# Moving a weight-slice load behind the activation statistics, and feeding the output projection from a bf16 copy of its weight in DRAM

## The chip, the cores and the metric

One Trainium2 chip, all 8 cores, each running the same program on its own share of the data. The time is device microseconds of the slowest core. Nothing is exchanged between the cores; each reads and writes its own tensors in HBM.

## What is computed

A layer norm, a linear attention with a decay, a gated feed-forward branch with sign weights, and a residual. Cut to what matters:

```
xn = layernorm(x)                                  # x is (4, 2048, 2048)
Q = relu(xn @ Wq.T + bq) * decay ; K = relu(xn @ Wk.T + bk) * decay
V = xn @ Wv.T + bv
KV   = einsum('bhnd,bhne->bhde', K, V) ; Ksum = K.sum(n)
out  = einsum('bhnd,bhde->bhne', Q, KV) / (Q . Ksum + EPS)
s    = out @ Wo.T + bo
xn2  = layernorm(xn)
g    = silu(xn2 @ sign(weight).T * max|weight| * gamma + beta)
y    = x + s * g
```

## The kernel before, in words

A batch of 2048 tokens belongs to two cores. Each core owns 1024 tokens (the "own" half) for Q, the branch and the output, and computes K, V and the sum KV over all 2048 tokens itself, so it also reads the other core's half of x ("oth").

The program is written as five instruction streams, one for each engine, recorded by helper functions: `ve`, `gp`, `sc`, `te` for VectorE, GpSimd, ScalarE and TensorE, and `dma` (L164) and `wslice_dma` (L169) for transfers. Each stream runs in the order in which it is recorded. `wslice_dma` loads a column slice of a weight in four DMAs; on the "gpsimd" stream a DMA may convert f32 in DRAM to bf16 on its way. GpSimd's DMAs all go through one queue, q0 in the profile; those of SP and of ScalarE go through q1 and q10.

Before each instruction `waits` (L128) writes the waits for what it depends on. A dependency is a pair of a semaphore and a count. For the engines' own semaphores the count is taken as given. For those listed in DMA_SEMS the helper puts the semaphore's count so far in the recording in its place, whatever count the pair holds (L130 to L134):

```
for s, n in deps:
    if s in DMA_SEMS:
        n = P.cur(s)
```

The stages, in order:

1. Start. GpSimd loads the two bias rows (`d_bk` and `d_bv`, L270 and L271, both on semaphore "wx") and the K and V weight slices 0 and 1 (L301 and L302): each slice is 4 DMAs for WkB and 4 for WvB, of 128 x 4 x 512 elements. SP and ScalarE load the own half of x in f32, 16 pieces of 512 KB into two buffers xf (`emit_slab2`, L321). ScalarE casts each piece to xbf and squares it (xsq); VectorE adds up both sums; TensorE reduces them over the partitions (L380, L387).
2. `flush_half(0)` (L409) turns the sums into mean and deviation and sends two rows through DRAM (sr) to lhsT2. `emit_wsum` (L474) sums the weight slice's columns. Then GpSimd issues 16 DMAs for the other half of x (L539, xbf<-xoq), f32 to bf16.
3. K and V, for dt = 0 to 3, a slice of 512 columns each, and for each 16 token tiles tc. For a tile TensorE does 16 matmuls for K (L660) and one for the rank-2 correction by mean and bias (L665, which depends on `d_bk`), the same for V (L679, L684, on `d_bv`), and the KV products of the tile before (L639). ScalarE evicts both (L671, L690). In dt = 0, behind tiles 3 to 6, TensorE also reduces the statistics of the other half (`emit_oth_stats`, L551: squares on ScalarE L557, sums on VectorE L578 and GpSimd L581, L590 and L597 on TensorE). At the end of dt the slice dt + 2 is loaded (L710). For dt 0 and 1 `xn_build_tt` (L504) builds the normalized own half: a broadcast on TensorE (L214), then 32 operations on GpSimd (L517, L523). With dt = 2 GpSimd issues the first Q weights (L623 to L625, 12 DMAs, Wcol<-wqT).
4. A barrier over all engines and semaphores, Q (L788), a barrier, the attention products (L836 to L874), a barrier.
5. The branch. GpSimd loads three column slices of Wo (L886 to L888, 12 DMAs, WcolO<-woT), SP the slices of the sign weights in f32, one ahead (`load_ws`, L771, WsB<-wsT); ScalarE takes their sign (L893), VectorE their maximum (L896), TensorE multiplies (L904), 32 matmuls a slice. WsB has two buffers.
6. A barrier, 32 silu operations on ScalarE (L947), then the output projection, 16 steps of 32 matmuls (L962) with Wo slices in three buffers. VectorE forms the result (L969, L977, the latter with xres, loaded on ScalarE's queue), SP stores it (yT<-outF), GpSimd loads the slice three ahead (L987).

Of the kernel before, what the change touches and what calls it, by code (L numbers as in the profile page):

```python
# [8 lines left out]
BF16 = mybir.dt.bfloat16  # L9
# [34 lines left out]
def build_program(D=2048, TOWN=1024, DTILE=512, debug=False):  # L44
# [12 lines left out]
    ap = {}  # L57

    def dram(name, shape, dt=F32, kind="ExternalInput"):
        ap[name] = nc.dram_tensor(name, list(shape), dt, kind=kind).ap()  # L60
# [12 lines left out]
    dram("ident", (128, 128))  # L73
    dram("sr0", (2 * TOWN // 128, 128), F32, kind="Internal")
    dram("sr1", (2 * TOWN // 128, 128), F32, kind="Internal")
    dram("yT", (D, TOWN), kind="ExternalOutput")
    if debug:
        dram("d_sacc", (128, 4 * TC), kind="ExternalOutput")
# [11 lines left out]
    P = Emitter()  # L90
# [9 lines left out]
    with ExitStack() as es0:  # L100
# [27 lines left out]
        def waits(eng, deps):  # L128
            need = {}
# [3 lines that stand above are left out]
                if n > need.get(s, -1):  # L133
                    need[s] = n  # L134
            for s, n in need.items():
                W(eng, s, n)
# [27 lines left out]
        def dma(eng, out, in_, s_name, deps=()):  # L164
            waits(eng, deps)
            P.op(eng, lambda E, out=out, in_=in_: E.dma_start(out=out, in_=in_).then_inc(sem[s_name], 16))
            return (s_name, P.bump(s_name, 16))

        def wslice_dma(wname, dst, c0, width, s_name, deps=(), eng="gpsimd", nsplit=4):  # L169
            waits(eng, deps)  # L170
            last = None
            step = KC // nsplit
            for j in range(nsplit):
                src = ap[wname].rearrange("(kc p) c -> p kc c", p=128)[
                    :, j * step:(j + 1) * step, c0:c0 + width]
                d = dst[:, 0:KC * width].rearrange("p (kc c) -> p kc c", c=width)[
                    :, j * step:(j + 1) * step, :]
                P.op(eng, lambda E, d=d, src=src: E.dma_start(out=d, in_=src).then_inc(sem[s_name], 16))  # L178
                last = (s_name, P.bump(s_name, 16))
            return last  # L180
# [8 lines left out]
        def bank_dep(i):  # L189
            return [bank[i].prod] if bank[i].prod else []  # L190
# [69 lines left out]
        WkB = [e3(nc.sbuf_tensor(f"WkB{i}", [128, KC * DTILE], BF16)) for i in range(2)]  # L260
        WvB = [e3(nc.sbuf_tensor(f"WvB{i}", [128, KC * DTILE], BF16)) for i in range(2)]
        wkr = [Res(), Res()]
# [26 lines left out]
        ksem = ("wl0", "wl1")  # L289
        vsem = ("wl2", "wl3")  # L290
        dW = {}

        def load_kv_slices(dt):
            p = dt % 2
            dWk = wslice_dma("wkT", WkB[p], dt * DTILE, DTILE, ksem[p], deps=wkr[p].users)
            wkr[p].users = []
            dWv = wslice_dma("wvT", WvB[p], dt * DTILE, DTILE, vsem[p], deps=wvr[p].users)
            wvr[p].users = []
            dW[dt] = (dWk, dWv)

        load_kv_slices(0)  # L301
        load_kv_slices(1)  # L302

        wc_r = [Res(), Res(), Res()]
        qsem = ("qw0", "qw1", "qw2")
# [4 lines left out]
        def load_q(dq):  # L310
            b = dq % 3
            dWq[dq] = wslice_dma("wqT", Wcol[b], dq * 128, 128, qsem[b], deps=wc_r[b].users)
            wc_r[b].users = []
# [160 lines left out]
        def emit_wsum(dt, bkk, bkv):  # L474
            p = dt % 2
            c0 = dt * DTILE
            bank_take(bkk, deps=[dW[dt][0], d_ones])
            for kc in range(KC):
                dm_ = te(lambda E, kc=kc, p=p, bkk=bkk: E.matmul(  # L479
                    out=pb[bkk][0:1, 0:DTILE], lhsT=onescol[:, :],  # L480
                    rhs=WkB[p][:, kc * DTILE:(kc + 1) * DTILE],
                    start=(kc == 0), stop=(kc == KC - 1)), inc=(kc == KC - 1))
            bank_prod(bkk, dm_)
            wkr[p].users.append(dm_)
            dE = ve(lambda E, bkk=bkk, c0=c0: E.tensor_copy(  # L485
                out=krhs2[0:1, c0:c0 + DTILE], in_=pb[bkk][0:1, 0:DTILE]),
                deps=bank_dep(bkk))
            bank_use(bkk, dE)
            dKR[dt] = dE
            bank_take(bkv, deps=[dW[dt][1], d_ones])  # L490
            for kc in range(KC):
                dm2 = te(lambda E, kc=kc, p=p, bkv=bkv: E.matmul(
                    out=pb[bkv][0:1, 0:DTILE], lhsT=onescol[:, :],
                    rhs=WvB[p][:, kc * DTILE:(kc + 1) * DTILE],
                    start=(kc == 0), stop=(kc == KC - 1)), inc=(kc == KC - 1))
            bank_prod(bkv, dm2)
            wvr[p].users.append(dm2)
            dE2 = ve(lambda E, bkv=bkv, c0=c0: E.tensor_copy(
                out=vrhs2[0:1, c0:c0 + DTILE], in_=pb[bkv][0:1, 0:DTILE]),
                deps=bank_dep(bkv))  # L500
            bank_use(bkv, dE2)
            dVR[dt] = dE2
# [28 lines left out]
        flush_half(0)  # L531
        emit_wsum(0, 2, 3)

        d_xoth = {}
        d_own_done = ("ac", P.cur("ac"))
        for q in range(NQ):
            for pl in range(TC // 2):
                blk = (q * (TOWN // 256) + pl) * KCq * 128
# [7 lines left out]
                    deps=([d_own_done] if q == 0 and pl == 0 else []))  # L546
# [66 lines left out]
                    last_evac[1] = dEs  # L613


        for dt in range(NDT):
            if dt == 1:
                es_sl.close()
# [3 lines left out]
            if dt == min(2, NDT - 1):  # L622
                load_q(0)  # L623
                load_q(1)
                load_q(2)  # L625
            p = dt % 2
            c0 = dt * DTILE
            kvb = [4 + i for i in range(HPD)]
# [22 lines left out]
            for tc in range(2 * TC):  # L651
# [7 lines left out]
                for kc in range(KC):  # L659
# [8 lines left out]
                    deps=[d_bk, fl[0], dKR[dt]])  # L668
# [5 lines left out]
                    deps=kt_r[kbuf].users + bank_dep(kb) + [fl[1]])  # L674
# [3 lines left out]
                for kc in range(KC):  # L678
# [8 lines left out]
                    deps=[d_bv, fl[0], dVR[dt]])  # L687
# [6 lines left out]
                    deps=vx_r[vbuf].users + bank_dep(vb) + [fl[2]])  # L694
# [14 lines left out]
            if dt + 2 < NDT:  # L709
                load_kv_slices(dt + 2)  # L710
# [4 lines left out]
            for i in range(HPD):  # L715
# [3 lines left out]
                    deps=bank_dep(kvb[i]))  # L719
# [3 lines left out]
        if debug:  # L723
# [27 lines left out]
        WcolO = [es7a.enter_context(nc.sbuf_tensor(f"WcolO{i}", [128, KC * 128], BF16))  # L751
                 for i in range(3)]
        wo_r = [Res(), Res(), Res()]
        osem = ("ow0", "ow1", "ow2")
        dWo = {}

        def load_wo(do):
            b = do % 3
            dWo[do] = wslice_dma("woT", WcolO[b], do * 128, 128, osem[b], deps=wo_r[b].users)
            wo_r[b].users = []  # L760

        es6 = ExitStack()
# [19 lines left out]
        for dq in range(KC):  # L782
            b = dq % 3
# [16 lines left out]
            if dq + 3 < KC:  # L800
# [12 lines left out]
                 deps=[("dv", P.cur("dv"))])  # L813
# [16 lines left out]
        for tc in range(TC):  # L830
# [24 lines left out]
            for h in range(H):  # L855
# [5 lines left out]
                    deps=ot_r[ob].users + [dZ])  # L861
# [22 lines left out]
                                                 side="right"))  # L884

        load_wo(0)  # L886
        load_wo(1)
        load_wo(2)  # L888
        for do in range(KC):
            if do + 1 < KC:  # L890
# [3 lines left out]
                     deps=sgr[pw].users + [dWs[do]])  # L894
# [5 lines left out]
            for tt in range(NTT):  # L900
                bi = (do * NTT + tt) % 4
                bank_take(bi, deps=[dSg, d_xn2, d_xn2v])
                for kc in range(KC):
# [17 lines left out]
                deps=bank_dep(6))  # L921
# [8 lines left out]
                 deps=bank_dep(7))  # L930
# [21 lines left out]
        for do in range(KC):  # L952
# [5 lines left out]
            for tt in range(NTT):  # L958
                bi = (do * NTT + tt) % 4
                bank_take(bi, deps=[dWo[do]])  # L960
                for kc in range(KC):
# [12 lines left out]
                    deps=of_r[buf].users + [dsil[(do, tt)]] + bank_dep(bi))  # L974
# [120 lines left out]
```

## Time and profile before

| | |
|---|---|
| median of 3 runs | 1323.84 us (1322.86 to 1352.89) |
| the profiled execution's own time | 1320.12 us |
| its span, slowest core | 1318.6 us (cores: 1308.3 to 1318.6) |
| mean granted TensorE clock of that core | 0.904 |
| TensorE matmul busy | 971.2 us, 74% of the span |
| VectorE, ScalarE, GpSimd busy | 309.3, 256.9, 278.9 us |
| HBM read, written | 109.22 MB, 8.40 MB |

The span runs from the first to the last instruction of the slowest core. All rows are of that core. In the views a time that opens a row is the start, in us from the start of the span. "POOL" is GpSimd, "DVE" VectorE, "ACT" ScalarE, "PE" TensorE, and a q behind the name is the engine's part that issues DMAs.

### The profile page before, as it was taken

The numbers are of one execution on the slowest core, as the hardware profiler recorded it, in microseconds if no ns is written. First come the engines' busy times: TensorE is split into PE (matmuls) and PEld (weight loads), VectorE is DVE, ScalarE is ACT, GpSimd is POOL, SyncE is SP. The second block draws the span as 40 slices with busy tenths as digits, with TensorE's granted clock in tenths as the row PEclk, the third lists the DMA queues.
The fourth block names the chain that finished last, engine by engine and source line by source line (L and its number), as shares of the span: only waits on it lengthen the run. The fifth ranks groups of instructions, "written<-read, shape, count | busy, mean of one in ns | idle before, by whom it ended". The sixth has DMA issues, their size and how long they took to land.

```text
span 1318.6 us, 15648 instructions; the slowest of 8 cores (1308.3 to 1318.6 us)
## 1 busy us (share of the span) xinstructions
PE 971.2 (74%) x4433; PEld 426.1 (32%) x4433; DVE 309.3 (23%) x609; ACT 256.9 (19%) x391; POOL 278.9 (21%) x330
## 2 busy tenths in 40 slices
PE   0001093433998999999999999999734479985998
PEld 0001031111443444344444444444322224432443
DVE  0344402221002000100000000400276635541443
ACT  1222211111111111011111111112222322227000
POOL 4000033333004800285000000344260020001341
PEclk9999996666998999999999999999855589997999
DMA  9933090000009000625000000688000094524998
GB/s 153 176 75 95 16 118 11 1 0 1 1 1 128 0 1 1 85 44 48 0 1 0 1 0 1 81 80 78 4 1 1 1 170 133 160 65 66 236 218 199
DMA packets 141296, 80.87 MB, mean 61 GB/s; under 512 B 71408, under 2 KB 137120, under 8 KB 141216
## 3 DMA queue, kind: packets, MB, share of 16 engines
q0 software_dynamic: 93120, 37.78, 25.6%
q1 hardware_dynamic: 41568, 29.51, 7.6%
q10 hardware_dynamic: 6528, 12.58, 3.0%
q8 instruction: 42, 0.69, 0.2%
q14 instruction: 38, 0.31, 0.1%
HBM read 109.22 MB, written 8.40 MB: 89 GB/s over the span
## 4 chain that ended last, share of the span: by engine, by line
PE 66%; DVE 9%; DMA 7%; ACT 6%; issue 5%; POOL 3%; DVEq 1%; SPq 1%; ACTq 0%; POOLq 0%
PE pb L660 18%; PE pb L679 17%; PE pb L788 9%; PE pb L962 7%; PE pb L904 7%; DMA xf<-xq 6%; DVE otile L858 3%; POOL s L581 3%; ACT gRaw L947 2%; DMA WsB<-wsT 2%; PE pb L684 2%; PE pb L665 2%; DVE s L371 1%; PE pb L639 1%; ACT xsq L557 1%
## 5 line engine op out<-in xcount | busy, mean ns | idle before, releaser
L660 PE MATMUL pb<-WkB,xbf 128*128 128x512 bf16 x1024 | 243.1, 393 | 0.1
L679 PE MATMUL pb<-WvB,xbf 128*128 128x512 bf16 x1024 | 232.1, 380 | 0.0
L660 PEld LDWEIGHTS pb<-WkB,xbf 128*128 128x128 bf16 x1024 | 99.9, 100 | 119.8 <-issue 20.8
L679 PEld LDWEIGHTS pb<-WvB,xbf 128*128 128x128 bf16 x1024 | 94.9, 98 | 120.3 <-issue 14.5
L962 PE MATMUL pb<-outT,WcolO 128*128 128x512 bf16 x512 | 116.0, 391 | 16.4 <-DVE outF L969 13.9
L904 PE MATMUL pb<-xn2T,SgB 128*128 128x512 bf16 x512 | 113.0, 383 | 10.7 <-ACT SgB L893 10.7
L380 PE MATMUL pb<-onescf,s 128*128 128x1 f32 x16 | 4.5, 348 | 151.4 <-DVE s L368 150.7
L788 PE MATMUL pb<-xn_own,Wcol 128*128 128x512 bf16 x512 | 112.4, 383 | 2.1 <-DVE KVbf L717 2.1
L178 POOL DMA_DIRECT2D WcolO<-woT x64 | 47.6, 768 | 271.6 <-ACT gRaw L947 128.0
L178 POOL DMA_DIRECT2D Wcol<-wqT x64 | 47.6, 769 | 270.5 <-PE pb L788 270.5
L671 ACT ACTIVATE Ktile<-pb,grd 128x512 bf16<-128x512 f32 x64 | 44.0, 687 | 298.3 <-PE pb L665 275.5
L690 ACT ACTIVATE Vext<-pb,gr 128x512 bf16<-128x512 f32 x64 | 44.2, 691 | 204.1 <-PE pb L684 204.1
L485 DVE CAST krhs<-pb 1x512 bf16<-1x512 f32 x4 | 2.7, 678 | 339.9 <-PE pb L479 339.9
L962 PEld LDWEIGHTS pb<-outT,WcolO 128*128 128x128 bf16 x512 | 51.2, 100 | 80.8 <-issue 24.1
L904 PEld LDWEIGHTS pb<-xn2T,SgB 128*128 128x128 bf16 x512 | 50.3, 99 | 73.2 <-issue 14.8
L866 PE MATMUL pb<-identb,otile 128*128 128x128 bf16 x128 | 33.9, 265 | 53.1 <-DVE otile L858 50.3
L788 PEld LDWEIGHTS pb<-xn_own,Wcol 128*128 128x128 bf16 x512 | 50.4, 99 | 63.7 <-issue 4.5
L597 PE MATMUL pb<-onescf,s 128*128 128x1 f32 x16 | 4.5, 348 | 72.9 <-POOL s L581 71.8
L380 PEld LDWEIGHTS pb<-onescf,s 128*128 128x128 f32 x16 | 4.0, 311 | 151.7 <-issue 151.7
L858 DVE TENSOR_SCALAR otile<-pb,stok 128x128 bf16<-128x128 f32 x128 | 44.9, 351 | 23.4 <-DVE otile L858 12.2
L871 ACT CAST outT<-pb 128x128 bf16<-128x128 f32 x128 | 34.1, 266 | 80.4 <-PE pb L866 79.8
L893 ACT ACTIVATE SgB<-WsB 128x2048 bf16<-128x2048 f32 x16 | 30.6, 1911 | 83.4 <-DMA WsB<-wsT 81.9
(103 smaller groups left out, 768.3 us busy)
## 6 DMA issues: line engine op xcount, KB each, us to landing
WsB<-wsT SPq DMA_DIRECT2D x64, 256.0 KB, 4.0
WkB<-wkT POOLq DMA_DIRECT2D x16, 512.0 KB, 14.5
WvB<-wvT POOLq DMA_DIRECT2D x16, 512.0 KB, 24.0
Wcol<-wqT POOLq DMA_DIRECT2D x64, 128.0 KB, 3.7
WcolO<-woT POOLq DMA_DIRECT2D x64, 128.0 KB, 8.5
xres<-xT ACTq DMA_DIRECT2D x16, 512.0 KB, 7.8
yT<-outF SPq DMA_DIRECT2D x16, 512.0 KB, 7.6
xf<-xq SPq DMA_DIRECT2D x8, 512.0 KB, 7.0
```

Of the source, the lines that this page charges most:

```text
L178: P.op(eng, lambda E, d=d, src=src: E.dma_start(out=d, in_=src).then_inc(sem[s_name], 16))
L581: d2 = gp(lambda E, k2=k2: E.tensor_tensor(out=s2[:, :], in0=s2[:, :], in1=xsq[:, k2 * 256:(k2 + 1) * 256], op=ALU.add), deps=[dQ, d2])
L660: te(lambda E, kc=kc, kb=kb, tc=tc, p=p: E.matmul(out=pb[kb][:, 0:DTILE], lhsT=xbf[:, kc * SEQ + tc * 128:kc * SEQ + tc * 128 + 128], rhs= ...
L671: dEK = sc(lambda E, kb=kb, kbuf=kbuf, tc=tc: E.activation(out=Ktile[kbuf][:, :], in_=pb[kb][:, 0:DTILE], func=AF.Relu, scale=grd[:, tc:tc ...
L679: te(lambda E, kc=kc, vb=vb, tc=tc, p=p: E.matmul(out=pb[vb][:, 0:DTILE], lhsT=xbf[:, kc * SEQ + tc * 128:kc * SEQ + tc * 128 + 128], rhs= ...
L690: dEV = sc(lambda E, vb=vb, vbuf=vbuf, tc=tc: E.activation(out=Vext[vbuf][:, :].rearrange("p (h c) -> p h c", c=129)[:, :, 0:128], in_=pb[ ...
L788: dP = te(lambda E, kc=kc, bi=bi, b=b, tt=tt: E.matmul(out=pb[bi][:, 0:NT], lhsT=Wcol[b][:, kc * 128:(kc + 1) * 128], rhs=xn_own[:, kc * T ...
L858: dO = ve(lambda E, bi=bi, col=col, h=h, ob=ob: E.tensor_scalar(out=otile[ob][:, :], in0=pb[bi][:, col:col + 128], scalar1=stok[:, h:h + 1 ...
L866: dT = te(lambda E, ob=ob, tb=tb: E.matmul(out=pb[tb][:, 0:128], lhsT=otile[ob][:, :], rhs=identb[:, :], start=True, stop=True))
L871: dC = sc(lambda E, h=h, tb=tb, tloc=tloc: E.copy(out=outT[:, h * TOWN + tloc:h * TOWN + tloc + 128], in_=pb[tb][:, 0:128]), deps=bank_dep ...
L904: dP = te(lambda E, kc=kc, bi=bi, tt=tt, pw=pw: E.matmul(out=pb[bi][:, 0:NT], lhsT=SgB[pw][:, kc * 128:(kc + 1) * 128], rhs=xn2T[:, kc * T ...
L962: dP = te(lambda E, kc=kc, bi=bi, b3=b3, tt=tt: E.matmul(out=pb[bi][:, 0:NT], lhsT=WcolO[b3][:, kc * 128:(kc + 1) * 128], rhs=outT[:, kc * ...
```

## The change

Three edits:

- The loads of K and V slice 1 (8 DMAs) move in the GpSimd stream from the start to a place behind `flush_half(0)` and `emit_wsum(0, 2, 3)`, ahead of the 16 loads of the other half of x. Their first DMA waits for the ScalarE work that is recorded by then (`d_own_done`).
- A new internal DRAM tensor woTb in bf16. With dt = 2, behind the 12 Q loads, GpSimd issues 8 DMAs that copy woT (f32) to woTb, DRAM to DRAM, 256 rows of 2048 columns each, on semaphore "wx".
- `load_wo` takes its slices from woTb, on SP's stream and queue in place of GpSimd's, and depends on the copy (`d_woc`).

```
@@
+    dram("woTb", (D, D), BF16, kind="Internal")
@@
-        def load_kv_slices(dt):
+        def load_kv_slices(dt, extra=()):
             p = dt % 2
-            dWk = wslice_dma("wkT", WkB[p], dt * DTILE, DTILE, ksem[p], deps=wkr[p].users)
+            dWk = wslice_dma("wkT", WkB[p], dt * DTILE, DTILE, ksem[p],
+                             deps=wkr[p].users + list(extra))
...
         load_kv_slices(0)
-        load_kv_slices(1)
@@
         flush_half(0)
         emit_wsum(0, 2, 3)
+        d_own_done = ("ac", P.cur("ac"))
+        load_kv_slices(1, extra=[d_own_done])
         d_xoth = {}
-        d_own_done = ("ac", P.cur("ac"))
         for q in range(NQ):
@@
+        d_woc = None
         for dt in range(NDT):
...
                 load_q(2)
+                for j in range(8):
+                    rb = (D // 8) * j
+                    d_woc = dma("gpsimd", ap["woTb"][rb:rb + D // 8, :],
+                                ap["woT"][rb:rb + D // 8, :], "wx")
@@
-            dWo[do] = wslice_dma("woT", WcolO[b], do * 128, 128, osem[b], deps=wo_r[b].users)
+            dWo[do] = wslice_dma("woTb", WcolO[b], do * 128, 128, osem[b],
+                                 deps=wo_r[b].users + [d_woc], eng="sync")
```

The lines of the changed kernel stand 1 to 8 further down (L660 is L667, L665 is L672).

The order on GpSimd (POOL) from the first weight loads to the first statistics operation of the other half, before; xoq is the other half of x:

```order
L178 DMA WkB<-wkT 128x4x512 x4
L178 DMA WvB<-wvT 128x4x512 x4
L178 DMA WkB<-wkT 128x4x512 x4
L178 DMA WvB<-wvT 128x4x512 x4
L166 DMA lhsT<-sr 1x8x128 [waits sa]
L166 DMA lhsT<-sr 1x8x128
L166 DMA xbf<-xoq 128x4x256 [waits ac]
L166 DMA xbf<-xoq 128x4x256 x15
L574 CAST s<-xsq 128x256 [waits ac,pe]
```

The same place, changed:

```order
L179 DMA WkB<-wkT 128x4x512 x4
L179 DMA WvB<-wvT 128x4x512 x4
L167 DMA lhsT<-sr 1x8x128 [waits sa]
L167 DMA lhsT<-sr 1x8x128
L179 DMA WkB<-wkT 128x4x512 [waits ac]
L179 DMA WkB<-wkT 128x4x512 x3
L179 DMA WvB<-wvT 128x4x512 x4
L167 DMA xbf<-xoq 128x4x256 [waits ac]
L167 DMA xbf<-xoq 128x4x256 x15
L576 CAST s<-xsq 128x256 [waits ac,pe]
```

The second set of WkB and WvB loads has moved from ahead of the two lhsT rows to between them and the 16 loads of the other half.

GpSimd at the end of dt = 1 and the start of dt = 2, changed (before, the row of woTb is not there and all else is the same):

```order
L518 TENSOR_TENSOR xn_own<-xbf,Mb 128x512 [waits dv,ac,gp]
L524 TENSOR_TENSOR xn_own<-xn_own,R1b 128x512 [waits dv,gp]
L179 DMA Wcol<-wqT 128x4x128 x12
L167 DMA woTb<-woT 32x16384 x8
L179 DMA Wcol<-wqT 128x4x128 [waits ld,lt0,lt1,lx0,wx,wl0,wl1,wl2,wl3,gx0,gx1,qw0,qw1,qw2,sa,sb,pe,dv,ac,gp]
```

The copy stands behind the last of the 32 operations of `xn_build_tt(1)` and the 12 Q loads.

SP from the first sign-weight slice on, changed (before, SP has the WsB rows alone; the 12 WcolO loads stood on GpSimd):

```order
L179 DMA WsB<-wsT 128x4x128 x3
L179 DMA WcolO<-woTb 128x4x128 [waits ld,lt0,lt1,lx0,lw0,wx,wl0,wl1,wl2,wl3,gx0,gx1,qw0,qw1,qw2,sa,sb,pe,dv,ac,gp]
L179 DMA WcolO<-woTb 128x4x128 x3
L179 DMA WcolO<-woTb 128x4x128 [waits wx]
L179 DMA WcolO<-woTb 128x4x128 x3
L179 DMA WcolO<-woTb 128x4x128 [waits wx]
L179 DMA WcolO<-woTb 128x4x128 x3
L179 DMA WsB<-wsT 128x4x128 x4
L179 DMA WsB<-wsT 128x4x128 [waits ac,dv]
```

The 12 Wo loads now stand ahead of the second sign-weight slice, and in the last stage each slice of Wo stands behind a store of yT.

## Rows read from the trace of the kernel before

**Rows 1.** The page: share of the chain that ended last, by engine.
```profile
PE 66%; DVE 9%; DMA 7%; ACT 6%; issue 5%; POOL 3%; DVEq 1%; SPq 1%; ACTq 0%; POOLq 0%
```

**Rows 2.** The chain that ended last: start us, us, what. The first 130 us.
```profile
33.17 13.23 DMA xf<-xq
...
64.11 9.79 DMA xf<-xq
...
126.89 5.16 DMA xf<-xq
```

**Rows 3.** Stretches of the start: us, busy PE, PEld, DVE, ACT, POOL, PEclk, DMA share, GB/s.
```profile
0.00:20.00 20.00, 0.00 (x0) 0.00 (x0) 0.63 (x6) 2.26 (x3) 13.29 (x22) 1.00 0.84 123
20.00:40.00 20.00, 0.00 (x0) 0.00 (x0) 0.29 (x1) 2.37 (x3) 0.00 (x0) 1.00 1.12 188
```

**Rows 4.** Timeline, 165 to 228 us: start, us, engine, line, operation [idle before].
```profile
168.52 11.90 POOL L166 DMA_DIRECT2D xbf<-xoq  x16
...
201.33 0.29 DVE L571 CAST s<-xbf 128x256 f32<-128x256 bf16 x1 [26.70 <-DMA xbf<-xoq]
...
206.25 1.06 ACT L557 ACTIVATE xsq<-xbf 128x1024 bf16<-128x1024 bf16 x1
...
225.89 0.56 PE L597 MATMUL pb<-onescf,s 128*128 128x1 f32 x2 [13.84 <-POOL s L581]
```

**Rows 5.** Stretches after dt 0, columns as in rows 3: slice 2 is loading alone.
```profile
400.00:412.00 12.00, 8.97 (x39) 3.62 (x40) 2.05 (x3) 0.27 (x1) 3.09 (x5) 0.95 1.14 153
412.00:425.00 13.00, 13.00 (x44) 4.44 (x44) 5.22 (x6) 1.38 (x2) 6.83 (x7) 0.78 1.17 171
425.00:440.00 15.00, 15.00 (x74) 6.32 (x72) 0.00 (x0) 2.73 (x4) 13.06 (x12) 1.00 0.02 4
```

**Rows 6.** Line L178 (weight loads) between 395 and 412 us: issues and landing.
```profile
L178 POOL DMA_DIRECT2D WkB<-wkT x4: 760/768/789, 396.1 to 398.3; - x4
L178 POOL DMA_DIRECT2D WvB<-wvT x4: 745/765/780, 399.9 to 402.1; - x4
...
DMA to landing us min/median/max: 7.6/17.0/24.5
```

**Rows 7.** Timeline, 557 to 603 us, around the start of dt = 2.
```profile
562.58 0.38 PE L665 MATMUL pb<-krhs,lhsT 2*128 2x512 bf16 x1
...
602.96 8.95 POOL L178 DMA_DIRECT2D Wcol<-wqT  x12
```

**Rows 8.** Stretches of dt = 2, columns as in rows 3.
```profile
603.00:618.00 15.00, 15.00 (x74) 6.46 (x72) 0.00 (x0) 2.63 (x4) 8.91 (x13) 1.00 1.19 106
618.00:630.00 12.00, 12.00 (x57) 4.96 (x55) 0.00 (x0) 2.07 (x3) 0.00 (x0) 1.00 0.00 0
```

**Rows 9.** The chain, K groups around the wait at 205 to 227 us.
```profile
197.62 3.45 PE pb L660 x16
...
227.69 6.33 PE pb L660 x16
```

**Rows 10.** Timeline, the start of the branch, 1057 to 1089 us.
```profile
1057.08 8.98 POOL L178 DMA_DIRECT2D WcolO<-woT  x12 [79.66 <-DVE xn2T L822]
...
1059.00 8.93 PE L904 MATMUL pb<-xn2T,SgB 128*128 128x512 bf16 x32 [4.13 <-ACT SgB L893]
...
1071.46 7.07 PE L904 MATMUL pb<-xn2T,SgB 128*128 128x512 bf16 x32 [3.54 <-ACT SgB L893]
...
1088.65 21.53 PE L904 MATMUL pb<-xn2T,SgB 128*128 128x512 bf16 x99 [1.16 <-ACT SgB L893]
```

**Rows 11.** Line L178 between 1056 and 1180 us: SP's issues.
```profile
L178 SPq DMA_DIRECT2D WsB<-wsT x60: 367/505/2966, 1056.6 to 1162.7; - x60
```

**Rows 12.** Timeline, the start of the output projection.
```profile
1194.11 2.96 POOL L178 DMA_DIRECT2D WcolO<-woT  x4 [128.05 <-ACT gRaw L947]
...
1217.80 27.43 PE L962 MATMUL pb<-outT,WcolO 128*128 128x512 bf16 x114 [13.87 <-DVE outF L969]
1218.32 21.70 SPq L166 DMA_DIRECT2D yT<-outF  x5
```

## The prediction

> **What bounds the kernel now.** I read the chain of waits by engine first [rows 1]. TensorE holds 66% of it, and DMA 7%, most of that in the first 130 us, where ScalarE waits for the pieces of x. So an edit counts where TensorE waits, or at the start, where the x loads are the chain. Then I read, place by place, what ends last.
>
> At the start the chain runs through xf<-xq. The piece issued at 33.17 takes 13.23 us and the one at 64.11 takes 9.79, where one issued at 126.89 takes 5.16 [rows 2]. In between lie the 16 weight DMAs of slices 0 and 1, which keep the DMA engines full (share 0.84, then 1.12 [rows 3]).
>
> Around 205 us TensorE waits 13.84 us for GpSimd's sums of the other half of x. That chain of ScalarE and GpSimd begins with the square at 206.25. VectorE had waited 26.70 us for the 16 transfers of the other half, until 201.33, since the wait counts all 16; they were issued from 168.52 on [rows 4]. So those transfers had 4.9 us of slack, no more.
>
> At dt = 2 TensorE is full. The first L665 runs at 562.58, while GpSimd is still busy with xn_own and issues the Q loads only at 602.96 [rows 7]. The branch and the output projection wait little for Wo: their waits come from the sign weights, and from xres and silu.
>
> **Part 1: slice 1 moves.** Two effects of opposite sign.
>
> Gain at the start. Slice 0 stands ahead of slice 1 in the queue in both kernels, so nothing changes until slice 0 is through. The stretches to 40 us moved 123 GB/s x 20 us + 188 x 20 = 6.2 MB [rows 3]; slice 0 is 4.2 MB as written (8 x 512 KB), and four x pieces are 2.1 MB. So slice 0 is through at about 39 us, and of the two slow pieces the one at 33.17 is helped for its second half only: 5 us. The one at 64.11 loses all contention: 9.79 - 5.16 = 4.6, say 5. Together -10 us (bounds -7 and -14, the latter if the first is helped in full: 8 + 5).
>
> Loss at the other half's transfers. The 8 weight DMAs now stand ahead of them in the same queue. The same 8 DMAs for slice 2, alone, are issued from 396.1 on and the DMA engines go idle at 425 [rows 5, 6]: 29 us. The 16 transfers took 201.3 - 168.5 = 33 us. Now they land at 168.5 + 29 + 33 = 230.5. The squares need them and start there, not at 206.25: +24 us. Nothing absorbs it: the chain from the first square to L597, 19.6 us, stays as it is, TensorE is in order and stands behind it, and the three later rounds hang on TensorE's own progress. Bounds +20 and +28 (4 us either way for the latency counted twice, or a slower mix). Part 1 comes to +14. The weights of slice 1 are needed only at 400 us, so their own delay costs nothing.
>
> **Part 2: the copy.** Its 8 DMAs signal on "wx". The bias rows d_bk and d_bv are on "wx" too, and L665 and L684 depend on these. The helper `waits` puts the semaphore's count at recording time in place of the pair's. When dt = 0 and 1 are recorded that is 2 x 16 = 32; when dt = 2 is recorded the copy's 8 DMAs are already in, so it is 32 + 8 x 16 = 160. The first L665 of dt = 2 therefore waits until the whole copy has landed. Behind it on TensorE stands everything: V, KV, all of dt = 2 and 3, Q. ScalarE and VectorE wait with it. The order shows the same "waits wx" in both kernels; only the count differs.
>
> When does the copy land? GpSimd issues it behind the 12 Q loads. Those fill the DMA engines until 618, and then these are idle [rows 8]. The copy reads 16.8 MB and writes 8.4 MB. The trace shows no DRAM-to-DRAM transfer, so I bound it. Slice 2 read 8.4 MB, converted it and wrote to SBUF, in 29 us [rows 5, 6]. If reading sets the pace, the copy takes twice that less one latency, 56 us. If it is the traffic on HBM, writes included, it is three times as much, 84 us; at the better stretch of rows 5 (171 GB/s written is 342 read) 25.2 MB take 74. All eight cores copy at once, so I lean to the traffic and take 74, with bounds 54 and 105 (the upper one for writes that cost twice a read: 33.6 MB at 320). TensorE goes on at 618 + 74 + 1 = 693, against 562.6: +130 us (bounds +109 and +161).
>
> The Trainium skill, "DMA: Bandwidth & Descriptors", section "Where 436 GB/s comes from", gives about 358 GB/s of HBM for each core. The 342 of rows 5 agrees with it. By the page 25.2 MB would take an estimated 70 us, and the sum would be 4 us less.
>
> After such a wait the clock is low. After the wait at 205 us a K group took 6.33 us in place of 3.45 [rows 9]: +3 (bounds +1, +5) for the V group behind the wait.
>
> **Part 3: Wo from the copy, on SP.** In the branch 12 Wo loads now stand in SP's queue ahead of the second sign slice. Before, they ran beside it on another queue, and that already cost: the first slice's matmuls end at 1067.9, two more at 7.07 us each would bring the fourth to 1082.1, and it begins at 1088.65 [rows 10]; 6.6 us are there to win. Against this SP needs 12 x 0.5 = 6 us to issue them (up to 3.0 for one when the queue backs up [rows 11]), and 12 loads of the same number of runs took 15 us for Wq [rows 8]. If the bf16 ones take half, the second slice comes as before and the next ones early: -3. If they take 15, it comes about 6 us late. I take -3, bounds -6 and +7.
>
> In the output projection the load for slice 3 was issued at 1194.11; on SP it stands behind the first store of yT, at 1218.32 [rows 12]. TensorE resumes at 1217.8 with half a slice (3.5 us) and then wants slice 3, at 1221.3. Issued at about 1219 behind a 512 KB store (5.2 us for such a transfer [rows 2]), it lands near 1226: +5, bounds 0 and +10. Later slices have two slices of time, 14 us, and are hidden. Part 3: +2.
>
> **Sum.** -10 + 24 + 130 + 3 + 2 = +149 us on the profiled execution's 1320.1: 1469 us. That execution lies 3.7 us under the median of the three runs, which changes nothing here. All lower bounds together give 1320 - 14 + 20 + 109 + 1 - 6 = 1430, all upper ones 1320 - 7 + 28 + 161 + 5 + 17 = 1524.
>
> **Rivals.**
>
> A, the copy at reading pace. The engines convert at the rate of slice 2 and HBM is no limit: 56 in place of 74, so 1451 us. For it: in rows 3 x pieces beside weights came to about the same read rate as the weights alone. Against it: the writes must go somewhere.
>
> B, the copy far slower. DRAM to DRAM with conversion uses the engines half as well, 148 us: the wait grows by 74, 1543 us. For it: nothing in the trace shows this kind of transfer, and its pieces are of another shape (32 x 16384). Against it: rows 8 show even 256-byte runs at share 1.19.
>
> C, the small runs on SP. Wo is now read in runs of 256 bytes where it was 512, and every sign slice waits behind 12 such loads. The branch then starts 7 us late and the last stage waits 10: 17 in place of 2, 1484 us. The Trainium skill, "DMA: Bandwidth & Descriptors", section "Specifications", asks for at least 512 bytes for the full rate. No row here shows reads that short; rows 8 show writes of 256 bytes.
>
> D, the other side: no wait at L665. Place: the first L665 of dt = 2. If its wait is met by the two bias rows (32), the copy runs under 200 us of matmuls that need no DMA, its price is 0, and the kernel comes to 1320 - 10 + 24 + 2 = 1336, 1.2% slower, which is no change within 2%. The point that decides is the count in that one wait; the helper's text speaks against it. Even then part 1 loses more than it wins, so none of the cases is faster.
>
> **How the numbers follow.** Forecast 0.52, A 0.22, B 0.10, C 0.13, D 0.03. The range 1430 to 1515 holds the forecast with its bounds, A and C; outside are B, D and the outermost corner, under 2 in 10. A measurement of this kernel can tell about 2% from no change. Every case but D is slower by over 8%: slower 0.97, within 2% 0.02, faster 0.01.
>
> **What would show it.** In the changed profile: TensorE idle for some 130 us at the first L672 (the old L665) of dt = 2, released by the DMA woTb<-woT; GpSimd's woTb issues right behind the 12 Q loads; DMA share near 1 for 74 us with TensorE at rest. L571's wait (L573 now) ends near 230 - 10 = 220 us, and the wait before L597 is longer by about 24. The x piece of the second round lands in 5 us. A pause of some 5 us before slice 3 of the projection. I am wrong if TensorE goes through dt = 2 without a pause, if the pause is under 109 or over 161 us, or if the other half's transfers land before the fourth tile is done.

## The result and the profile after

The changed kernel takes 1477.1 us, the kernel before 1323.3: ratio 1.1165, 95% interval 1.1143 to 1.1187. It is slower by 154 us. Some executions of either kernel fall into a second, slower state with a lower granted clock; the times measured are medians of the others, while the expectations below start from 1479, the median of all ten. The profiled execution took 1476.05 us, where 1469 was predicted, with a span of 1474.5; before, 1320.12 and 1318.6.

The first view to read is who waited for whom; columns: engine, line, what it waited for, us in total, times, longest. The changed kernel:

```profile
ACT Ktile L678 <- PE pb L672: 387.8, 61, 150.9
...
PE pb L672 <- DMA woTb<-woT: 131.3, 1, 131.3
```

One wait, once, of 131.3 us, on TensorE, at the first K correction of dt = 2, and the DMA that ends it is the copy of Wo. ScalarE's longest wait (150.9) is the same pause seen from behind. The chain that ended last does not name the copy. For the same stretch it says:

```profile
569.45 5.52 PE pb L667 x16
574.96 130.96 another core or an unknown queue
705.92 0.35 issue
706.27 0.58 PE pb L672
```

No core waits for another here. "Unknown queue" is a gap in that view, and the waits view closes it. The timeline around it answers to [rows 7]; the issues of the copy stand right behind the Q loads, and the V group behind the pause takes 5.15 us, where without a pause such a group takes 3.63:

```profile
569.38 5.59 PE L667 MATMUL pb<-WkB,xbf 128*128 128x512 bf16 x16
...
615.46 8.95 POOL L179 DMA_DIRECT2D Wcol<-wqT  x12
624.31 4.08 POOL L167 DMA_DIRECT2D woTb<-woT  x8
706.27 0.58 PE L672 MATMUL pb<-krhs,lhsT 2*128 2x512 bf16 x1 [131.31 <-DMA woTb<-woT]
706.79 5.15 PE L686 MATMUL pb<-WvB,xbf 128*128 128x512 bf16 x16
```

The stretches show the DMA engines full and all five engines at rest (columns as in rows 3), with TensorE's clock granted at 0.50, its 1.2 GHz level. They answer to [rows 8]:

```profile
632.00:706.00 74.00, 0.00 (x0) 0.00 (x0) 0.00 (x0) 0.00 (x0) 0.00 (x0) 0.50 0.96 111
706.00:712.00 6.00, 5.73 (x18) 2.04 (x18) 0.00 (x0) 0.69 (x1) 0.00 (x0) 0.67 0.00 0
```

At the start, the chain's x loads (the answer to [rows 2]) and the timeline of the other half's transfers (to [rows 4]):

```profile
34.48 9.13 DMA xf<-xq
62.35 5.10 DMA xf<-xq
```

```profile
156.59 0.35 SPq L167 DMA_DIRECT2D sr<-tacc  x1
...
159.56 3.02 POOL L179 DMA_DIRECT2D WkB<-wkT  x4
...
165.47 11.92 POOL L167 DMA_DIRECT2D xbf<-xoq  x16
218.58 1.06 ACT L559 ACTIVATE xsq<-xbf 128x1024 bf16<-128x1024 bf16 x1 [20.98 <-DMA xbf<-xoq]
...
238.41 0.56 PE L599 MATMUL pb<-onescf,s 128*128 128x1 f32 x2 [7.85 <-POOL s L583]
```

ScalarE, which before came to the first square without a wait, now waits 20.98 us for the transfers. And the end, branch and projection (answers to [rows 10] and [rows 12]):

```profile
1201.32 7.45 SPq L179 DMA_DIRECT2D WcolO<-woTb  x12
...
1203.66 9.32 PE L912 MATMUL pb<-xn2T,SgB 128*128 128x512 bf16 x32 [4.13 <-ACT SgB L901]
...
1220.51 24.75 PE L912 MATMUL pb<-xn2T,SgB 128*128 128x512 bf16 x103 [7.53 <-ACT SgB L901]
```

```profile
1332.05 20.33 PE L970 MATMUL pb<-outT,WcolO 128*128 128x512 bf16 x80 [2.52 <-issue]
1366.27 6.48 PE L970 MATMUL pb<-outT,WcolO 128*128 128x512 bf16 x16 [13.88 <-DVE outF L977]
1377.49 92.32 PE L970 MATMUL pb<-outT,WcolO 128*128 128x512 bf16 x416 [4.75 <-DMA WcolO<-woTb]
```

To cut the 155.9 us into places I set the same milestones of the two timelines side by side. Those of the kernel before that were not shown yet:

```profile
165.56 0.34 SPq L166 DMA_DIRECT2D sr<-tacc  x1
...
557.09 5.56 PE L660 MATMUL pb<-WkB,xbf 128*128 128x512 bf16 x16
...
825.93 112.35 PE L788 MATMUL pb<-xn_own,Wcol 128*128 128x512 bf16 x512 [2.12 <-DVE KVbf L717]
...
1184.01 19.92 PE L962 MATMUL pb<-outT,WcolO 128*128 128x512 bf16 x80 [2.52 <-issue]
```

The one of the changed kernel:

```profile
971.32 110.67 PE L796 MATMUL pb<-xn_own,Wcol 128*128 128x512 bf16 x512 [2.19 <-DVE KVbf L724]
```

| milestone | before | after | later by | this stretch |
|---|---|---|---|---|
| statistics of the own half stored (sr<-tacc) | 165.56 | 156.59 | -9.0 | -9.0 |
| first reduction of the other half (L597, L599) | 225.89 | 238.41 | 12.5 | +21.5 |
| dt = 2 begins (L660, L667) | 557.09 | 569.38 | 12.3 | -0.2 |
| its first K correction (L665, L672) | 562.58 | 706.27 | 143.7 | +131.4 |
| Q begins | 825.93 | 971.32 | 145.4 | +1.7 |
| branch begins | 1059.00 | 1203.66 | 144.7 | -0.7 |
| projection begins | 1184.01 | 1332.05 | 148.0 | +3.4 |
| end of the span | 1318.6 | 1474.5 | 155.9 | +7.9 |

### The profile page after: what moved, and what is told of

It reads as the page before. It is cut to its first block, busy times and chain, and to the rows that moved or that the text cites. A ratio compares the mean times of both kernels' runs of the same rounds, so it can differ in the third digit from the quotient of the medians.

```text
span 1474.5 us, 15673 instructions; the slowest of 8 cores (1461.3 to 1474.5 us)
## 1 busy us (share of the span) xinstructions
PE 977.7 (66%) x4433; PEld 427.7 (29%) x4433; DVE 311.1 (21%) x609; ACT 256.9 (17%) x391; POOL 235.5 (16%) x274
## 4 chain that ended last, share of the span: by engine, by line
PE 58%; another core or an unknown queue 9%; DMA 8%; DVE 8%; ACT 5%; issue 5%; POOL 4%; SPq 1%; DVEq 1%; ACTq 0%; POOLq 0%
PE pb L667 15%; PE pb L686 15%; PE pb L796 8%; PE pb L912 7%; PE pb L970 6%; DMA xf<-xq 4%; DMA xbf<-xoq 3%; POOL s L583 3%; DVE otile L866 2%; ACT gRaw L955 2%; DVE s L372 1%; PE pb L672 1%; PE pb L691 1%; PE pb L646 1%
## 5 line engine op out<-in xcount | busy, mean ns | idle before, releaser
L667 PE MATMUL pb<-WkB,xbf 128*128 128x512 bf16 x1024 | 243.0, 392 | 0.1
L667 PEld LDWEIGHTS pb<-WkB,xbf 128*128 128x128 bf16 x1024 | 99.9, 100 | 119.7 <-issue 20.7
L970 PE MATMUL pb<-outT,WcolO 128*128 128x512 bf16 x512 | 119.1, 398 | 21.2 <-DVE outF L977 13.9
L672 PE MATMUL pb<-krhs,lhsT 2*128 2x512 bf16 x64 | 24.8, 387 | 131.3 <-DMA woTb<-woT 131.3
L672 PEld LDWEIGHTS pb<-krhs,lhsT 2*128 2x128 bf16 x64 | 5.8, 90 | 158.5 <-issue 158.5
L599 PE MATMUL pb<-onescf,s 128*128 128x1 f32 x16 | 4.5, 347 | 66.8 <-POOL s L583 65.8
L901 ACT ACTIVATE SgB<-WsB 128x2048 bf16<-128x2048 f32 x16 | 30.6, 1910 | 86.3 <-DMA WsB<-wsT 77.9
```

The source lines that it names most:

```text
L667: te(lambda E, kc=kc, kb=kb, tc=tc, p=p: E.matmul(out=pb[kb][:, 0:DTILE], lhsT=xbf[:, kc * SEQ + tc * 128:kc * SEQ + tc * 128 + 128], rhs= ...
L672: dPK = te(lambda E, kb=kb, c0=c0, tc=tc: E.matmul(out=pb[kb][:, 0:DTILE], lhsT=lhsT2[:, tc * 128:(tc + 1) * 128], rhs=krhs2[:, c0:c0 + DT ...
L970: dP = te(lambda E, kc=kc, bi=bi, b3=b3, tt=tt: E.matmul(out=pb[bi][:, 0:NT], lhsT=WcolO[b3][:, kc * 128:(kc + 1) * 128], rhs=outT[:, kc * ...
```

## The experiments

Each says from which kernel it starts. Ratios are against the kernel before, run on the same chip. A difference from the changed kernel can be taken from the medians or from the ratios; the two disagree by up to 4 us, and both are given where it matters.

**1. The copy on a semaphore of its own.**

```
-                                ap["woT"][rb:rb + D // 8, :], "wx")
+                                ap["woT"][rb:rb + D // 8, :], "wl4")
```

> The changed kernel with one word altered: the 8 copy DMAs signal on wl4, a semaphore that nothing else uses, in place of wx. Theory (the wait at the first K correction of dt = 2 is there only because the helper raises the bias rows' count to that of the copy): the 131.3 us wait goes, and with it 1.5 us of slow clock behind it, so 1479 - 133 = 1346 us, ratio to before 1.017. Rival 1 (the copy's traffic holds dt = 2 up in another way, or the bias rows are not the cause): still over 1400. Rival 2 (the copy is only moved in the way of the Q weights or the barrier behind dt = 3): between 1346 and 1400, with a new wait at the Q projection.

Measured: 1340.73 us, ratio 1.0121 (1.008 to 1.0161). The view of line L672 has no DMA among its releasers:

```profile
L672 PE MATMUL pb<-krhs,lhsT x64: 384/384/385, 172.3 to 834.2; 2*128 2x512 bf16 x64
its engine sat idle before it (us, times) until:
  issue: 27.1, 64
```

The copy still takes place, now beneath TensorE's full work (columns as in rows 3):

```profile
640.00:700.00 60.00, 60.00 (x286) 25.32 (x285) 0.00 (x0) 10.32 (x15) 0.00 (x0) 1.00 1.01 112
```

The copy runs at 112 GB/s as written, as before at 111, with TensorE busy 60.00 of 60 us. So the wait was one of bookkeeping alone. Both rivals fall. One word is worth 136 us by the medians and 138 by the ratios, 3 to 5 more than expected.

**2. Slice 1 back at the start.** The changed kernel with `load_kv_slices(1)` behind `load_kv_slices(0)` again.

```
         load_kv_slices(0)
+        load_kv_slices(1)
...
-        load_kv_slices(1, extra=[d_own_done])
```

> The changed kernel with the load of K and V slice 1 put back to the start; the copy and the Wo loads stay as changed. Theory (part 1 loses 21.5 us at the other half's transfers and wins 9 at the start, net 12.5): 1479 - 12.5 = 1466.5 us, ratio 1.108; the first reduction L599's successor stands near 226 us again and the x piece of the second round takes about 10 us. Rival (part 1 is neutral, the gap between the profiles up to dt = 2 is chance between cores): 1479.

Measured: 1465.99 us, ratio 1.1053 (1.1002 to 1.1105); faster than the changed kernel by 11 us (medians) or 15 (ratios), and the reduction is back at its old place:

```profile
224.82 0.56 PE L599 MATMUL pb<-onescf,s 128*128 128x1 f32 x2 [13.84 <-POOL s L583]
```

**3. The move of slice 1 alone,** in the kernel before, the same lines the other way, without the extra wait on ScalarE.

```
         load_kv_slices(0)
-        load_kv_slices(1)
...
         emit_wsum(0, 2, 3)
+        load_kv_slices(1)
```

> The kernel before with only the move of K and V slice 1 to ahead of the other half's loads. Theory: +12.5 us on 1323.4, so 1336, ratio 1.009. Rival (the gain of 9 us at the start and the loss are of the same size, or the loss is absorbed by later tiles): 1323 or less, ratio at most 1.000.

Measured: 1334.8 us, ratio 1.0085 (1.0063 to 1.0108), +11 us. Experiments 2 and 3 take the move away from one kernel and add it to the other. They agree with each other and with the 12.3 us of the milestones to within 3 us.

**4. Slice 1 behind the other half's loads,** in the kernel before: removed from the start, and after the loop of the 16 transfers

```
+        load_kv_slices(1)
         for sg in range(TC, 2 * TC):
```

> The kernel before with the load of K and V slice 1 moved behind the 16 loads of the other half instead of ahead of them. Theory (the loss comes only from slice 1 standing ahead of those loads in the queue, the gain only from clearing the start): the 9 us of the start stay and nothing is lost, 1323.4 - 9 = 1314.4 us, ratio 0.993. Rival (slice 1 disturbs dt = 0 wherever it stands near it, through GpSimd's issue time or through the rows of mean and deviation): 1323 or more.

Measured: 1316.28 us, ratio 0.994 (0.9921 to 0.996). The transfers are there before ScalarE is free:

```profile
159.76 11.90 POOL L166 DMA_DIRECT2D xbf<-xoq  x16
171.52 3.10 POOL L178 DMA_DIRECT2D WkB<-wkT  x4
...
195.68 0.29 DVE L571 CAST s<-xbf 128x256 f32<-128x256 bf16 x1 [29.04 <-DMA xbf<-xoq]
...
198.25 1.06 ACT L557 ACTIVATE xsq<-xbf 128x1024 bf16<-128x1024 bf16 x1
```

The gain stays (the measured 0.6% is 8 us of the 9 expected) and the loss is gone. The change's idea for the start was sound; it put the load 16 DMAs too early.

**5. Wo from the copy, on GpSimd's queue,** in the changed kernel.

```
-                                 deps=wo_r[b].users + [d_woc], eng="sync")
+                                 deps=wo_r[b].users + [d_woc])
```

> The changed kernel with the Wo slices loaded from the bf16 copy, but on GpSimd's queue as before, so that neither the sign weights nor the yT stores share a queue with them. Theory (SP's queue is what costs 3.4 us in the branch and the 4.75 us wait plus slow matmuls behind it in the projection, some 11 us against before): about 11 us faster than the changed kernel, 1468 us, ratio 1.109, or 1465 if the smaller reads also free the sign weights' loads. Rival (the 256-byte runs of the bf16 copy are what costs): no gain, 1479.

Measured: 1461.95 us, ratio 1.1032 (1.0991 to 1.1073): faster than the changed kernel by 15 us (medians) or 18 (ratios), more than the 11 to 14 expected. The branch runs without a pause, and the projection is as before:

```profile
1207.42 112.19 PE L912 MATMUL pb<-xn2T,SgB 128*128 128x512 bf16 x512 [4.13 <-ACT SgB L901]
...
1358.92 95.97 PE L970 MATMUL pb<-outT,WcolO 128*128 128x512 bf16 x432 [14.02 <-DVE outF L977]
```

The branch takes 111.8 us from the start of its first matmul to that of its last, where before it took 119.2 and in the changed kernel 122.6. So what was lost hangs on the move to SP. It doesn't clear the short runs, though, since the DMA view shows that the same slice in DRAM is moved in other packets on the other queue. A stretch of 60 us in the projection, about 4.5 MB of Wo as written in each; the share is that of the 16 DMA engines' time:

| kernel | window, us | Wo loads | queue: packets | share |
|---|---|---|---|---|
| before | 1240 to 1300 | f32 to bf16, GpSimd | q0: 18172 | 85.1% |
| changed | 1400 to 1460 | bf16, SP | q1: 19952, 1230 or so of them yT | 54.6%, less 18.5% for yT: 36% |
| experiment 5 | 1380 to 1440 | bf16, GpSimd | q0: 1632 | 29.0% |

On SP's queue Wo moves in packets of under 512 bytes, on GpSimd's in packets of 2.7 KB on average. The 18.5% for yT is what q1 takes in experiment 5, where it carries yT alone. The short packets take 36% where the long ones take 29%, so they cost something, but little. For the first 12 loads I estimate it from the same view: 7.0 us of all 16 engines on SP (1.10 MB take 63.3% of the 7.7 us from 1201.3 on, for 1.57 MB in all) against 4.5 in this run (13.4% of 33.5 us). Of the 7.53 us before slice 2 in the changed kernel up to 2.5 can be theirs.

**6. The copy made, but not used.** The changed kernel, with `load_wo` as in the kernel before (woT, f32, GpSimd).

> The control of the f32 copy and the remainder of part 3: the changed kernel, the bf16 copy as it is but not read by anyone, Wo from woT in f32 on GpSimd as before. Wait at dt = 2: 131 us in every theory. Time: 1320.1 + 12.5 + 131 + 1.5 = 1465 us for the profiled execution if the tail of the changed kernel (some 11 us from the branch on) is all owed to the Wo loads on SP; 1476 if it comes from elsewhere.

One execution: 1469.67 us, wait 133.8 us. Less 2.5 for the longer wait that is 1467, 2 us over the one value and 9 under the other. So most of the tail is owed to the Wo loads on SP. Beside experiment 5 it prices the loads from the bf16 copy against those from f32, both on GpSimd's queue: 8.5 us in the branch (120.3 against 111.8) and 2.0 in the projection (131.5 against 129.5). A single execution, so to a few us only.

**7. The copy in f32.** As 6, but woTb is an f32 tensor that nobody reads.

```
-    dram("woTb", (D, D), BF16, kind="Internal")
+    dram("woTb", (D, D), F32, kind="Internal")
```

> Measures the copy. The changed kernel, but the copy writes f32 to a scratch tensor nobody reads (16.8 MB read, 16.8 MB written), and Wo is loaded from woT in f32 on GpSimd as before. The wait at the first K correction of dt = 2 shows when it lands; with the bf16 copy the transfer took about 75.6 us (630.5 to 706). If HBM traffic sets its pace (25.2 MB in 75.6 us, 333 GB/s): 33.6 MB take 101 us, and the wait is 157 us. If the read side sets it: the same 75.6 and 131 us. If the conversion sets it: less than 75.6 us, a wait of about 105 us (the rate of 8.4 MB of reads in 27 us).

One execution, 1497.31 us. The wait and the stretch:

```profile
732.42 0.58 PE L672 MATMUL pb<-krhs,lhsT 2*128 2x512 bf16 x1 [159.14 <-DMA woTb<-woT]
```

```profile
630.00:732.00 102.00, 0.00 (x0) 0.00 (x0) 0.00 (x0) 0.00 (x0) 0.00 (x0) 0.50 0.95 161
```

159.1 us, against 157 by traffic, 131 by reads and 105 by conversion. The reads are the same as in 6 and there is no conversion, yet the wait is 25 us longer. I let each copy begin 15 us after the first Q load is issued, when the Q loads are through [rows 8]. Then 33.6 MB took 103 us (629 to 732), 326 GB/s. The bf16 copy's 25.2 MB took 75.6 us in the changed kernel (333 GB/s) and 77.9 in experiment 6 (323). So the pace goes by bytes read plus bytes written. That this is a limit of HBM is argued, not shown: a limit on the sum inside the DMA engines was not tried apart. Such a one would have to let through the 342 GB/s of reads and 171 of writes to SBUF of [rows 5].

**8. The second sign slice first.** The changed kernel with `load_ws(1)` ahead of `load_wo(0)` to `load_wo(2)`.

```
+        load_ws(1)
         load_wo(0)
...
-            if do + 1 < KC:
+            if do + 1 < KC and do > 0:
```

> The changed kernel with one reordering in SP's stream: the second sign-weight slice is issued ahead of the first 12 Wo loads, not behind them. The L912 matmuls took 122.6 us from first to last start in the changed kernel, 119.2 before, 111.8 with Wo on GpSimd's queue. Theory (the branch loses to the Wo loads standing ahead of the second slice in one queue): the wait of 7.5 us before the second slice goes and the branch takes 111 to 115 us, 1479 - 9 = 1470 us. Rival (SP's 12 issues and the third slice behind them only shift the wait by one slice): 118 us or more, 1475 or more.

Measured: 1471.2 us, ratio 1.1128 (1.109 to 1.1167), 5 to 6 us faster than the changed kernel. But the branch took 119.4 us, not 111 to 115:

```profile
1204.27 16.44 PE L913 MATMUL pb<-xn2T,SgB 128*128 128x512 bf16 x64 [4.13 <-ACT SgB L902]
...
1224.72 99.33 PE L913 MATMUL pb<-xn2T,SgB 128*128 128x512 bf16 x448 [4.02 <-ACT SgB L902]
```

The second slice follows without a pause; the third, now behind the 12 Wo loads, makes one of 4.0 us. The rival is right in the branch: the wait has moved by one slice. The theory is nearer in the time, but the profiled execution (1473.41 us) is only 2.6 us faster than that of the changed kernel, and the branch accounts for 3.2. Where the medians' further 3 us come from is open.

**9. Only the later Wo slices on GpSimd.** The changed kernel; slices 3 to 15 go through GpSimd's queue (with semaphores wl0 to wl2), the first three stay on SP.

```
+            late = do >= 3
-            dWo[do] = wslice_dma("woTb", WcolO[b], do * 128, 128, osem[b],
-                                 deps=wo_r[b].users + [d_woc], eng="sync")
+            dWo[do] = wslice_dma("woTb", WcolO[b], do * 128, 128,
+                                 ("wl0", "wl1", "wl2")[b] if late else osem[b],
+                                 deps=wo_r[b].users + [d_woc],
+                                 eng="gpsimd" if late else "sync")
```

> The changed kernel with the first three Wo slices on SP as changed and the 13 later ones on GpSimd's queue. Theory (in the projection it is the yT stores ahead of the Wo loads in SP's stream that cost): the projection from first to last L970 takes 129.5 us as before, not 137.4, so 1479 - 8 = 1471 us, with the branch still at 122.6. Rival (the projection is slowed by the 256-byte reads or by HBM traffic): 137, 1479.

Measured: 1471.3 us, ratio 1.1129 (1.1097 to 1.1161), 5 to 6 us faster where 8 were expected. After its usual 14 us pause the projection runs through:

```profile
1367.07 96.06 PE L973 MATMUL pb<-outT,WcolO 128*128 128x512 bf16 x432 [14.01 <-DVE outF L980]
```

The pause at slice 3 is gone, and the branch (first to last matmul 1204.2 to 1327.2) is as slow as in the changed kernel. So in the projection it is SP's stream that costs, where the load stands behind the store of yT. The changed kernel's trace says the same: SP issues slice 3 only at 1367.29, right behind the first store and 35 us after the projection's first matmul, where GpSimd before issued it 10 us after. The packets differ too, but these four loads landed 6.3 to 7.3 us after issue, and experiment 5's took 5.0, so at most some 2 us of the pause of 4.75 are theirs.

**10. All three mended:** the copy on its own semaphore, slice 1 behind the other half's loads, Wo from the copy on GpSimd's queue.

> The changed kernel with three mends: the copy on a semaphore of its own, slice 1 behind the other half's loads, the Wo slices from the bf16 copy on GpSimd's queue. Theory (each of the three losses is undone and the 9 us of the start stay; the smaller Wo reads give up to 3 us in the branch): 1323.4 - 9 - 0 to 3 = 1311 to 1315 us, ratio 0.991 to 0.994. Rival (the copy costs something in dt = 2 or in the Q loads): above 1320.

Measured: 1305.98 us, ratio 0.9869 (0.9849 to 0.9889), beyond the 0.991 to 0.994 expected, and faster than both kernels: by 1.3% than before (small, but clear of 1 by its interval) and 11.6% than the change as made. During the copy TensorE is nearly full:

```profile
605.00:690.00 85.00, 83.78 (x396) 35.38 (x402) 2.54 (x6) 13.09 (x19) 2.59 (x6) 1.00 0.95 106
```

Experiment 4 alone came to 1316.28, so copy and bf16 loads give 10 us, where I had allowed them 0 to 3. The profiles of the two place them: 7.1 in the branch (120.1 to 113.0) and 3.5 in the projection (133.2 to 129.7). What I had not looked at is the time that the f32 loads hold the DMA engines, in the table of experiment 5: three times that of the bf16 ones for the same bytes written. They hold up the sign weights beside them: at the start of the branch those land 9.5 us after issue in the kernel before, and 4.8 in experiment 5.

## Why the prediction was right, point by point

**Part 2, the wait.** Predicted +130, measured 131.3 in the profile and 138 between the medians of the changed kernel and experiment 1. Both steps hold. The count: experiment 1 shows that the wait hangs on the semaphore's name alone. The pace: bounds from 54 to 105 us for the copy, 74 taken for the traffic on HBM; the copy began when the Q loads had left the queue, 15 us after their first issue (615.5 + 15 = 630.5), and took 75.6. Taking the traffic was an argument when it was made; rival A (56 us, reads) falls by experiment 7, where the reads are the same as in 6 and the copy takes 25 us longer. Rival B (148 us) is excluded by the trace. The page's 358 GB/s (the Trainium skill, "DMA: Bandwidth & Descriptors", section "Where 436 GB/s comes from") would have given an estimated 70 us. The copies here ran at 323 to 333, under that figure.

**The clock behind it.** +3 predicted, 1.5 measured in the V group (5.15 in place of 3.63), within the bounds.

**Part 1.** Gain -10 predicted, -9.0 measured, but not split as I had it. The first helped piece began 1.3 us later (34.48) and took 9.13 us in place of 13.23, so it gave 2.8, not 5. The piece of the second round took 5.10, as said. When the next one had landed, the chain was 6.4 us ahead; the last 2.5 us came in later rounds, which the prediction gave nothing, and no run shows their cause. So the total is near by some luck. Loss +24 predicted, +21.5 measured. The transfers landed at 218.6, which is 227.6 on the clock of before, not 230.5. The step that was too large is the 33 us of the 16 transfers: slice 1 took 30.5 us (first issue 159.56, its last DMA landed at about 190) against 29, and the transfers, issued long before, needed only the 28.4 us from there on. Their own latency was hidden behind slice 1; that is what the bound of 4 us was for. Net +14 against 12.3.

**Part 3 is the term that was mis-sized.** +2 predicted with bounds -6 and +17, +11.3 measured (3.4 in the branch, 7.9 in the projection). The places were right, the prices not.

In the branch I took -3, by the assumption that bf16 loads take half of 15 us and so end before the second slice is wanted. SP took 7.45 us to issue the 12, against the 6 reckoned, and the last of them landed at 1212.5, 11 us after the first issue. The sign of slice 2 came only at 1218.24. The wait before it was 7.53 us, where before it was 3.54 [rows 10]; but the two later waits, 1.89 and 1.16 us, went, so that all waits together grew by 0.9 us only. The other 2.4 us are slower matmuls: behind the pause of 7.53 us the clock was at 0.50, behind the one of 3.54 it was not. The same again behind the pause of 4.75 us in the projection (columns as in rows 3; the first line is before, the others changed):

```profile
1071.50:1075.00 3.50, 3.50 (x17) 1.61 (x18) 0.01 (x1) 0.00 (x0) 0.00 (x0) 1.00 1.36 172
1220.50:1224.00 3.50, 3.49 (x9) 1.27 (x10) 0.06 (x1) 1.91 (x1) 0.00 (x0) 0.50 0.60 168
1377.50:1382.00 4.50, 4.50 (x11) 1.57 (x12) 0.08 (x1) 0.00 (x0) 0.00 (x0) 0.50 0.99 176
```

In the projection the wait at slice 3 was 4.75 us, 5 predicted. Left out was the clock: TensorE came back from its usual pause at the low level, ran 16 matmuls in 6.48 us, paused again, and came back at the low level a second time. So 432 matmuls took 98.8 us where they had taken 96.1, and the first 80 took 0.4 more. I had priced the clock behind the long wait of dt = 2 and at nothing in part 3; it cost 2.4 us here and 2.7 there.

The mechanism, Wo loads on SP's stream in order, was the right one; experiments 5, 8 and 9 bear it out. Rival C named the same places and gave the short runs as a part of the cause. Its price of 17 us was nearer to 11.3 than my 2. The short packets are there, and by the shares under experiment 5 they can hold up to 2.5 us in the branch and 2 in the projection; no run moves them to SP's queue and back without moving the loads as well, so their part stays open. A gain from bf16, which I set at 3 us, was larger too, but shows only once the loads are off SP.

**Rival D** (no wait at L672, 1336 us) is what experiment 1 built. It measured 1340.7, in the profiled execution 1344.72. That is 5 to 9 us more, of the size of part 3's miss.

The error of 7 us on the profiled execution (1476.05 against 1469) is part 3's 9 us. The others, -2 for part 1, +1 for the wait and -1.5 for the clock, make up the difference; that they are small each is the mechanism's merit, that they nearly cancel is chance.

## What to carry to other kernels

A helper that waits for "all that is so far recorded on this semaphore" makes every later DMA on it a dependency of every earlier user: give a new transfer a semaphore that nothing in the loop waits for, and read the counts, since the names of the waits do not change. When a load is moved out of a crowd, look at what stands behind its new place in the queue and how much slack that has (here 4.9 us); one place further back it kept the gain and cost nothing. A load that goes onto the stream which also issues the stores inherits their waits. When a load changes its type or its queue, read its packets and share in the DMA view: the address pattern in the source doesn't tell them.

## What the runs showed of the hardware that was not expected

A DRAM-to-DRAM copy on all 8 cores ran at 333 and 323 GB/s of reads and writes together for each core (25.2 MB in 75.6 and 77.9 us, f32 to bf16) and at 326 without conversion (33.6 MB in 103 us): converting cost nothing that shows. Beneath TensorE's matmuls the copy cost them nothing either (60.00 us busy of 60, 286 matmuls; before, without a copy, 59.16 us busy and 282 matmuls in the same 60).

In loads of 128-column slices to SBUF it was otherwise. On GpSimd's queue Wo from f32 with conversion went in 18172 packets of some 250 bytes and held the 16 DMA engines 85.1% of 60 us; from bf16 without conversion it went in 1632 packets of 2.7 KB and held them 29.0%, for the same 4.5 MB written. Whether the conversion or the packets' size costs the time was not tried apart. On SP's queue the bf16 slices went in packets of under 512 bytes and took about 36%. The Trainium skill's page "DMA: Bandwidth & Descriptors" (section "Specifications") asks for at least 512 bytes for the full rate. The trace agrees in direction, 36% against 29%, though the queue is another as well.
